# Four engines' loops run over 48 items a turn in place of 12 in a two-layer graph kernel

### What is the reference?

```python
x = _layernorm(x + _L0_gnn_ref(x, src, dst, W0, a_left, a_right), axis=-1)

# second layer, _L1_gnn_ref with row = src, col = dst
msg = jnp.concatenate([x[col], edge_attr, edge_t], axis=1)   # 128 + 32 + 32
agg = jax.ops.segment_sum(msg, row, num_segments=x.shape[0])
out = agg @ Wm + bm
out = 0.5 * out + (x @ Wr + br)
x = _layernorm(x + out, axis=-1)
```

### What was edited?

In the part of the record stage with early sums, the loops of SyncE, ScalarE, TensorE and VectorE get a body of 8 groups (48 items) in place of 2 groups (12 items). From group 36 on, three engines then make 4 turns and have 7 groups (42 items) in line behind the loop, in place of 19 turns and one group; SyncE makes 4 turns and has 6 groups in line, in place of 19 turns. The helper `rounds` counts turns from zero and adds `begin`. GpSimd's loop is not touched, nor are the loops without early sums.

```diff
--- before.py
+++ after.py
@@ -52,6 +52,7 @@
 PACK = 4
 PACKED_ONES = sum(1 << DIGIT * n for n in range(PACK))
 REST = 16
+LONG = 8
 OUT = float(1 << KC.bit_length())
 WRITTEN = NB // (2 * SLOTS) * 2
 assert WRITTEN * SLOTS + DEPTH > NB
@@ -101,15 +102,15 @@
 LOOPS = (K - DEPTH) // SLOTS
 
 
-def rounds(eng, n, first, work, begin=0):
-
-    with eng.Fori(begin // 2, n // 2) as pair:
-        i = pair * 2
-        for c in range(first, first + 2 * SLOTS):
+def rounds(eng, n, first, work, begin=0, per=2):
+
+    turns = (n - begin) // per
+    with eng.Fori(0, turns) as turn:
+        i = turn * per + begin if begin else turn * per
+        for c in range(first, first + per * SLOTS):
             work(i, c)
-    if n % 2:
-        for c in range(first, first + SLOTS):
-            work(n - 1, c)
+    for c in range(first, first + (n - begin - turns * per) * SLOTS):
+        work(begin + turns * per, c)
 
 
 def skewed(eng, step, loops=LOOPS):
@@ -795,7 +796,7 @@
                 step(i, c)
                 beside(i - begin // SLOTS, c - DEPTH)
 
-            rounds(eng, LOOPS, DEPTH, both, begin // SLOTS + 2)
+            rounds(eng, LOOPS, DEPTH, both, begin // SLOTS + 2, 2 if eng is nc.gpsimd else LONG)
             for c in range(DEPTH, 2 * DEPTH):
                 both(LOOPS, c)
 
@@ -835,7 +836,7 @@
                 load_early(i - begin // SLOTS, c - DEPTH)
                 load(i, c)
 
-            rounds(sp, LOOPS - 1, SLOTS, both, begin // SLOTS + 2)
+            rounds(sp, LOOPS - 1, SLOTS, both, begin // SLOTS + 2, LONG)
             for c in range(SLOTS, SLOTS + DEPTH):
                 both(LOOPS - 1, c)
             last = [(k % SLOTS, sp.value_load(g.moved[0:1, k:k + 1], min_val=16, max_val=16 * CH * KC)) for k in range(K - SLOTS, K)]
```

### What does the profiler show before the change?

How to read it: one execution, slowest core, us unless ns; L and a number is a source line. 1 busy time by engine, 2 the same in 40 slices (tenths; PEclk the granted TensorE clock), 3 DMA queues, 4 the chain that set the end, 5 groups by cost and what they waited for, 6 DMA issues and landing times. The chain is left out here.

```text
span 4771.9 us, 152390 instructions
## 1 busy us (share of the span) xinstructions
PE 3342.9 (70%) x32248; PEld 3001.4 (63%) x32249; DVE 2973.9 (62%) x15118; ACT 2769.2 (58%) x7055; POOL 3294.5 (69%) x3453
## 2 busy tenths in 40 slices
PE   4667676766666776666876666676677776776996
PEld 3656666655655666565665556566666666666886
DVE  6676666776666666666754444456555555555777
ACT  1666665666555565555644444356555555555898
POOL 1777777777777777775777777777777777776221
PEclk7777767777677666777887888899888899888998
DMA  4322222222222222223565566577888888886776
GB/s 109 58 53 54 54 52 54 54 53 54 54 55 55 54 55 54 54 54 79 141 138 138 135 142 139 133 175 182 184 183 185 182 185 181 184 185 166 230 232 189
DMA packets 771039, 563.33 MB, mean 118 GB/s; under 512 B 555405, under 2 KB 568660, under 8 KB 770448
## 3 DMA queue, kind: packets, MB, share of 16 engines
q1 hardware_dynamic: 653600, 302.72, 32.8%
q0 software_dynamic: 116976, 256.48, 19.1%
HBM read 445.32 MB, written 115.33 MB: 117 GB/s over the span
## 5 line engine op out<-in xcount | busy, mean ns | idle before, releaser
L857 POOL DMA_INDIRECT records<-rec,to x1639 | 1628.2, 993 | 542.2 <-issue 461.7
L544 POOL DMA_INDIRECT rows<-node_table,meta x1639 | 1575.9, 962 | 520.4 <-issue 464.7
L967 PE MATMUL ps_g<-wm,feat 128*128 128x128 f32 x3624 | 931.7, 344 | 0.0
L627 PE MATMUL ps_o<-rows,wgt 128*128 128x130 f32 x3624 | 764.5, 376 | 101.3 <-DVE wgt L718 97.9
L880 ACT ACTIVATE apart<-dsts,nid 128x512 bf16<-128x512 int32 x453 | 326.4, 720 | 800.7 <-DMA feat<-feat_h 800.4
L627 PEld LDWEIGHTS ps_o<-rows,wgt 128*128 128x128 f32 x3624 | 653.9, 270 | 122.1 <-DVE wgt L718 117.0
L609 PE MATMUL ps_x<-identb,rows 128*128 128x128 bf16 x3624 | 387.3, 271 | 487.1 <-DMA rows<-node_table,meta 454.3
L966 PE MATMUL ps_g<-first,hot_t 128*128 x5436 | 694.9, 242 | 0.0
L1015 DVE TENSOR_SCALAR rel<-meta,b 128x4 f32<-128x4 int32 x453 | 122.0, 269 | 898.7 <-DMA feat<-feat_h 831.3
L967 PEld LDWEIGHTS ps_g<-wm,feat 128*128 128x128 f32 x3624 | 660.6, 227 | 0.0
L609 PEld LDWEIGHTS ps_x<-identb,rows 128*128 128x128 bf16 x3624 | 295.3, 123 | 562.8 <-DMA rows<-node_table,meta 519.8
(11 more groups left out here) (227 smaller groups left out, 6627.0 us busy)
## 6 DMA issues: line engine op xcount, KB each, us to landing
dsts<-dst_h SPq DMA_DIRECT2D x453, 256.0 KB
rec3e<-records SPq DMA_DIRECT2D x246, 258.0 KB
feat<-feat_h SPq DMA_DIRECT2D x453, 128.0 KB
rec<-records SPq DMA_DIRECT2D x152, 258.0 KB, 3.1
rec<-records POOLq DMA_DIRECT2D x151, 258.0 KB, 3.0
rows<-node_table,meta POOLq DMA_INDIRECT x1639
records<-rec,to POOLq DMA_INDIRECT x1639
meta<-meta_h SPq DMA_DIRECT2D x907, 4.0 KB
```

The costliest lines, as they stand in the source:

```text
L544: pool.indirect_dma_start(out=rows[:, s, j, :], out_offset=None, in_=g.table_d, in_offset=bass.IndirectOffsetOnAxis(ap=meta[:, s, j, 0:1], ...
L627: mm = nc.tensor.matmul(ps_o[u][:, 0:SW], wgt[:, u, j, :], rows[:, (c - 2) % SLOTS, j, 0:SW], start=j == 0, stop=j == CH - 1)
L857: pool.indirect_dma_start(out=g.rec_d, out_offset=bass.IndirectOffsetOnAxis(ap=to[:, s, j:j + 1], axis=0), in_=rec[:, s, j, :], in_offset= ...
L967: mm = nc.tensor.matmul(to_j, feat[:, s, j * P:(j + 1) * P], g.wm2[:, :], start=False, stop=True)
```

### What were the times without the change?

| | before |
|---|---|
| time, median of 3 runs | 4777.93 us |
| time of the profiled execution | 4773.54 us |
| its span | 4771.9 us |
| GpSimd (POOL) busy in the span | 3294.5 us, 69% |
| TensorE (PE), VectorE (DVE), ScalarE (ACT) busy | 70%, 62%, 58% |
| GpSimd busy, 2400 to 3000 us (no early sums) | 229.15 and 229.35 us of each 300 |
| GpSimd busy, 3300 to 3900 us (early sums) | 224.36 and 224.91 us of each 300 |
| DMA engines busy, mean, 3200 to 4250 us | 83% |
| queue "q14 instruction", 3200 to 4250 us | 175 packets, 1.43 MB |
| queue "q14 instruction", 2400 to 3000 us | 6 packets, 0.05 MB |

### What happened to the run time?

| | before | after |
|---|---|---|
| time, median of 4 runs | 4776.93 us | 4746.20 us |
| lowest and highest | 4771.79 to 4778.01 us | 4745.44 to 4755.03 us |
| span of the profiled execution | 4771.9 us | 4753.4 us |

The profiled execution of after (4755.03 us) is the slowest of its four, so its trace shows less of the gain than the median does.

A forecast was written before the change was run, and what follows sets the result against it. The prediction took GpSimd's row of scatters to bound the record stage with early sums. Removing 15 turns of 1.3 us saves 20 us, less 3 us for late transfers: 17 us, so 4761 us, between 4751 and 4780.

The forecast's parts named there:

- The path that sets the end: Record stage with early sums: GpSimd's indirect scatters, one after another at 0.98 us each, set the end; other engines feed them.
- the floor: GpSimd's idle time per scatter start without early sums, 0.306 us; with early sums, 24 us beyond it counted as lost.
- VectorE's silence at its turns: Early-sum loops: VectorE stood 18 times, 3.5 us on average, once per 12-item turn; claimed to cost GpSimd the 24 us.
- the late loads: After VectorE's gap of 4.03 us, it once waited 6.25 us for data, and GpSimd then stood 2.34 us.
- Fifteen turns at 1.3 us: Early-sum loops of four engines: turns fall from 19 to 4, each removed turn saving GpSimd 1.3 us, 20 us together.
- 3 us for transfers that are late anyway: Early-sum part: deduction from the 20 us for late transfers unrelated to turns, with DMA engines 83% busy.
- The way to the other side: Longer bodies: ScalarE and SyncE fetch code through busy DMA; 2.4 us per 12 items, 4799 us; slower had chance 0.11.

### Why was the prediction right in its sign and wrong in its cause and size?

**The cause, as the runs show it.** In the part with early sums, SyncE's own instruction stream set the pace, not GpSimd's. Between 3200 and 4225 us SyncE waited for a semaphore for 1.9 us in all, while between 2400 and 3000 us, without early sums, it had waited 169.3 us. An item cost it about 4.6 us of instructions, and at each turn of its 12-item loop it fell silent for about 4.4 us more than inside the body, while its code was fetched (instruction queue q14 moved 169 packets in that window, and 91 in kernels in which SyncE has no such silence). That made 59.6 us for 12 items, where GpSimd's scatters need 58.3 us for them (44.9 scatters of 0.994 us and 0.306 us of idle time): 1.3 us too much, 19 times, is 25 us. With 48 items a turn the silence comes three times in place of 18, SyncE falls below GpSimd's need, and GpSimd sets the pace again. The measured gain was 31 us, and 26 us in a second comparison. With SyncE's loop alone changed the kernel took 4754.5 us, against 4775.8 us before and 4750.0 us with the whole change. With SyncE's body halved to 6 items, which takes away the silence and leaves the work of each item, it took 4765.1 us against 4797.8 us.

**The path that sets the end was taken to be GpSimd's row of scatters, fed by the others.** Its idle time over the floor was real (20.5 us in the 1025 us window), and it is where the loss shows. But it is where the loss is felt, not where it is made. The question not asked was whether the engine that issues the loads ever waits. It hardly did, and that can be read from the trace of the kernel before.

**The loss was put to VectorE's silence at its turns, with the late loads as its echo: this step failed.** With ScalarE, TensorE and VectorE alone at 48 items, VectorE's silences fell to 3 in the window and the kernel took 4792.4 us, 17 us *more* than before (ratio 1.0034, 1.0021 to 1.0047). With SyncE alone at 48 items 17 of VectorE's 18 silences stayed, and 21 of 26 us were saved. The late loads were SyncE's own doing: the 6.25 us for which VectorE once waited for data ended at 3585.46 us, some 8 us behind a silence of SyncE from 3571.49 to 3577.25 us. What the three engines' turns are worth beside a SyncE that has time is the rest, about 5 us, which these runs cannot tell from nothing. Single silences of VectorE are felt all the same: in the trace of the kernel before, GpSimd's longest wait, 4.56 us, ended at 3992.76 us, behind a silence of VectorE of 3.65 us that ended at 3987.49 us.

That the time fell at all was luck as far as the stated cause goes: SyncE's loop was among the four that were lengthened, and lengthening the other three alone made the kernel 17 us slower.

**Fifteen turns at 1.3 us, less 3 us for transfers that are late anyway: the 1.3 us held, the 15 and the 3 us did not.** The 1.3 us came from GpSimd's idle time over its floor, 24 us, spread over the turns in the window; SyncE's 59.6 us less GpSimd's 58.3 us is the same 1.3 us, for another reason. But the loss went with all 19 turns, not with 15 of them, as the turns that are left come far enough apart for SyncE to make good each silence. And it went whole: from the first early-sum instruction to the last scatter GpSimd idled 24.7 us over its floor before, and 1.8 us in the repeated execution of the changed kernel, so there was no remainder of 3 us. Nineteen times 1.3 is 25 us, as good as the 26 us of the second comparison. The last 5 us up to the first comparison's 31 us have no cause shown; its interval reaches from 20 to 36 us.

**The way to the other side, code fetches that disturb, was half right.** It was priced at 4799 us, and the kernel with only the three engines' bodies lengthened took 4792.4 us. ScalarE's code had to be fetched at 48 items (the second instruction queue, q8, moved 71 packets of code in the window in place of 4). But VectorE fell silent only 3 times in the window, once for each turn, and not inside its body. It was SyncE whose transfers took longer to issue, 0.424 us in place of 0.405 us in the mean, which is 16 us over the window. That ScalarE's code packets are what held them up is not isolated: 23 of the 27 long issues lie within 2.5 us of such a packet. The change as a whole has the slower issues as well (0.433 us), but out of time that SyncE then has to spare. That SyncE would begin to fetch code at 48 items was wrong: it had done so at 12.

**What a turn costs depends on the length of the body.** With SyncE at 6 items a turn, 38 turns in all, the kernel saved at least about as much as with 48 items (ratio 0.9939, 0.9923 to 0.9956), as the pause at the turn of a 6-item body is 0.25 us. With two bound checks fewer for each item, and 12 items a turn, SyncE's silence vanished and the gain was the same (0.9931, 0.9917 to 0.9946). With the checks gone and 18 items a turn the silences came back, 11 in the window, and the gain stayed at 0.9935 (0.9918 to 0.9951). So a silence costs much only as far as it makes SyncE's whole turn longer than GpSimd's.

### What carries over to other kernels?

Before a loss is put to the engine that idles, look at the issuer of the loads: if it hardly ever waits for a semaphore over hundreds of microseconds, its instruction stream sets the pace, however few of its instructions count as busy, and each register load and bound check in it has a price. A loop's turn was cheap here where the body stayed with the engine (0.25 us) and cost some microseconds where it did not, so a shorter body did what a much longer one does. Lengthening the bodies of engines that are not the bottleneck is not neutral: it took 17 us here while the issuer was short of time, and nothing once it had some to spare.

### What did the hardware show that was not expected?

- Length of a body and silence at its turn, counted and read in the traces: 156 and 259 instructions on SyncE, a pause of about 0.25 us; 174 instructions on ScalarE, 0.21 us; 307 and 385 on SyncE, 3.2 to 5.3 us; 684 on ScalarE, 3.4 to 4.8 us in the changed kernel. In these kernels the border on SyncE lies between 259 and 307 instructions. The page "Runtime: NRT & Kernel Launch" of the Trainium skill, section "Instruction fetch mechanics", has most engines hold 512 instructions in two blocks of 256 that are filled in sequence, and a taken branch to a target outside the current two blocks wait for a fetch. That the engine waits behind the branch of a long body agrees with the pauses here, and the fetch is read from the packets of queue q14, 169 in the window with SyncE's body at 307 instructions and 91 at 156 or 259. But 307 instructions are fewer than 512, so to be under what the two blocks hold together was not enough for a body to stay. Where the bodies lie on the borders of the blocks no trace here shows.
- The same section says that fetching in sequence is hidden behind the issue of instructions. Inside the 48-item bodies the traces agree for VectorE: it has 3 silences in the window, one for each turn there. But with ScalarE, TensorE and VectorE at 48 items SyncE's transfer issues reached 1.5 us in place of 1.0 us, most of the long ones close to a packet of ScalarE's code. If the packets are the reason, which no run isolates, the fetch has a cost that another engine bears.
- One item's four transfers cost SyncE 1.6 us of issue (4 times 0.405 us) out of about 4.6 us. The rest is register loads, checks and address sums and the gaps between them: two bound checks fewer were enough to turn waits of 1.9 us in the window into 163.3 us, together with the silence that went with them.
